# One node tile instead of five in the last dispatch, a fifth early dispatch, and two smaller edits

**Profiler page.** How to read it: one execution, slowest core, us unless ns; L and a number is a source line. 1 busy time by engine, 2 the same in 40 slices (tenths; PEclk the granted TensorE clock), 3 DMA queues, 4 the chain that set the end, 5 groups by cost and what they waited for, 6 DMA issues and landing times.

```text
span 1014.2 us, 19439 instructions
## 1 busy us (share of the span) xinstructions
PE 838.1 (83%) x4834; PEld 722.9 (71%) x4835; DVE 507.6 (50%) x1798; ACT 323.0 (32%) x744; POOL 555.5 (55%) x586
## 2 busy tenths in 40 slices
PE   4887899877787877668999999994269999999994
PEld 2444677666576666547888888883269898999994
DVE  4674344687878787865455444443212223222221
ACT  2443222244442434223222222222023333434341
POOL 4453777777777676677777777765311212112221
PEclk9999999999988888988999999997579999999998
DMA  8877643333434243264666666665124342524221
GB/s 285 357 322 299 212 119 107 106 104 103 132 104 125 90 128 91 96 261 137 193 193 198 191 223 224 213 197 172 71 53 119 96 138 57 177 37 120 37 37 21
DMA packets 57491, 150.75 MB, mean 149 GB/s; under 512 B 11495, under 2 KB 34535, under 8 KB 49416
## 3 DMA queue, kind: packets, MB, share of 16 engines
q0 software_dynamic: 29120, 65.45, 24.8%
q1 hardware_dynamic: 22336, 44.64, 12.4%
q10 hardware_dynamic: 5960, 39.80, 10.2%
HBM read 105.70 MB, written 44.15 MB: 148 GB/s over the span
## 4 chain that ended last, share of the span: by engine, by line
PE 52%; DVE 17%; issue 9%; POOL 6%; DVEq 5%; DMA 5%; ACTq 2%; ACT 1%; SPq 1%; POOLq 0%
PE banks L1076 16%; PE banks L1068 16%; PE banks L869 8%; PE banks L827 4%; POOL ys L530 3%; DVE oh L1289 3%; PE banks L894 2%; DVE scratch L1357 2%; DVE scratch L1383 2%; POOL expert_rows L510 2%; DMA ln2b<-in_vecs 1%; DVEq L1275 1%; DMA out<-scratch,toki 1%; DVEq L1282 1%; PE banks L1055 1%
## 5 line engine op out<-in xcount | busy, mean ns | idle before, releaser
L530 POOL DMA_INDIRECT ys<-rel_messages,idx x392 | 376.1, 960 | 140.0 <-issue 128.0
L750 ACT ACTIVATE ys<-banks,eb1T 128x128 f32<-128x128 f32 x432 | 155.4, 367 | 348.0 <-PE banks L1068 323.4
L869 PE MATMUL banks<-ys,oh 128*128 128x256 f32 x784 | 204.7, 408 | 40.9 <-DVE oh L1289 40.9
L869 PEld LDWEIGHTS banks<-ys,oh 128*128 128x128 f32 x784 | 152.5, 203 | 72.8 <-issue 53.0
L580 POOL DMA_INDIRECT out<-scratch,toki x34 | 52.7, 1549 | 210.7 <-DVEq L1748 210.7
L1289 DVE TENSOR_SCALAR oh<-iota,dstf,ew 128x128 f32 x392 | 110.9, 363 | 36.9 <-DVE wsel L1629 12.1
L1068 PE MATMUL banks<-ys,xnT 128*128 128x128 f32 x896 | 111.0, 283 | 7.7 <-ACT ys L750 6.4
L1068 PEld LDWEIGHTS banks<-ys,xnT 128*128 128x128 f32 x896 | 108.1, 198 | 10.6 <-ACT ys L750 7.7
L1068 PE MATMUL banks<-ys,xn 128*128 128x128 f32 x832 | 100.0, 277 | 6.3 <-ACT ys L750 6.3
L1068 PEld LDWEIGHTS banks<-ys,xn 128*128 128x128 f32 x832 | 96.9, 192 | 8.7 <-ACT ys L750 7.8
L1076 PE MATMUL banks<-xnT,ys 128*128 128x256 f32 x448 | 101.6, 380 | 0.0
(11 more groups left out here) (218 smaller groups left out, 938.2 us busy)
## 6 DMA issues: line engine op xcount, KB each, us to landing
rel_messages<-ys SPq DMA_DIRECT2D x24, 1024.0 KB, 4.5
xnT<-in_ew ACTq DMA_DIRECT2D x18, 1024.0 KB, 6.5
xn<-in_ew ACTq DMA_DIRECT2D x18, 1024.0 KB, 7.3
ys<-expert_rows SPq DMA_DIRECT2D x56, 132.0 KB, 2.5
ys<-rel_messages,idx POOLq DMA_INDIRECT x392
out<-acc SPq DMA_DIRECT2D x5, 640.0 KB, 3.6
acc<-in_x SPq DMA_DIRECT2D x1, 1280.0 KB, 14.9
expert_rows<-padrows SPq DMA_DIRECT2D x9, 132.0 KB, 1.8
```

Source lines behind the costliest of these rows:

```text
L530: pool.indirect_dma_start(out=ring[:, q % SL, j, :], out_offset=None, in_=y_dram[:, :], in_offset=bass.IndirectOffsetOnAxis(ap=idx[:, c:c ...
L750: act.activation(h[:, m, :], up_banks[m % UB][:, m // UB * P:m // UB * P + P], ACT.Gelu, bias=eb1T[:, bass.ds(e, 1), m:m + 1].rearrange("p ...
L869: mm = pe.matmul(banks[:, bass.ds(p % 2, 1), 0:C], oh[:, k % 2, j, :], ring[:, slot, j, :] if isinstance(slot, int) else ring[:, bass.ds(s ...
```

**Timings so far.**

| what | value |
|---|---|
| median of 3 runs | 1016.36 us (1013.79 to 1020.42) |
| profiled execution | 1015.92 us |
| span in the profile | 1014.2 us |
| TensorE busy | 838.1 us (83%) |
| POOL busy | 555.5 us (55%) |
| VectorE, ScalarE busy | 507.6 us, 323.0 us |
| mean granted clock of TensorE | 0.936 of full |
| last fold of edges on VectorE ends (timeline) | 691.8 us |
| TensorE busy from 697 to 741 us (44 us) | 9.0 us |

**Computes.**

```python
xn = _layernorm(x)
x = x + gnn(xn, src, dst, edge_type, edge_weight) + mix(xn)   # messages summed over edges; linear attention + MLP
xf = _layernorm(x)
top_w, top_i = top_k(xf @ Wg + bg, 2)
top_w = softmax(top_w)
for e in range(8):
    h = gelu(xf @ W1[e] + b1[e])
    x = x + w_dense[:, e:e + 1] * (h @ W2[e] + b2[e])
```

**Change tried.** The early dispatches are now given by first tile, number of tiles and place. The fourth (tiles 5 to 9) stays at step 0, and a fifth, of tiles 1 to 4, is taken in at step 11. The loop behind the steps takes one tile a turn, tile 0, in buffers of its own, and its square root is made by ScalarE (with a reciprocal on VectorE) instead of POOL's power. POOL sends the fourth and fifth dispatch's rows between the additions that end the steps. SyncE loads the eight counts with one load, not eight. The last step's result is made behind the counts.

```diff
-DISPATCH = ((4, 5), (3, 8), (2, 10), (1, None))
+DISPATCH = ((20, 5, 5), (15, 5, 8), (10, 5, 10), (5, 5, 0), (1, 4, 11))
+ROUND_D = 3
...
             sp.wait_ge(counts_ready, 3)
+            filled = [sp.alloc_register(f"sp_filled{e}") for e in range(X)]
+            sp.load(filled, counti[0:1, 0:X])
             for e in range(X):
-                n = sp.value_load(counti[0:1, e:e + 1], min_val=0, max_val=NP)
+                n = sp.snap(filled[e], min_val=0, max_val=NP)
                 sp.dma_start(slot_dram[bass.ds(n + e * CAP, P), :], padrows[:, :]).then_inc(pads_sent, 16)
...
-                if q == window_group(LAST_D) + 3:
-                    deviation(LAST_D)
+                for d in range(ROUND_D, EARLY_D):
+                    if q == window_group(d) + (3 if d == ROUND_D else SL - 1):
+                        deviation(d)
...
-            for n in range((NG - EARLY - LEAD) // BLK, STEPS - 1):
+            for k, n in enumerate(range((NG - EARLY - LEAD) // BLK, STEPS - 1)):
+                scatter(ROUND_D + k)
                 add(n)
-
-            scatter(LAST_D)
...
-            with pool.Fori(0, pool.snap(cnt, min_val=1, max_val=NT // LG)) as k:
-                pool.wait_ge(var_ready, k + (EARLY_D + 1))
-                pool.tensor_tensor(rs3, var3, minus_half[:, :], ALU.pow).then_inc(rs_ready, 1)
+            with pool.Fori(0, pool.snap(cnt, min_val=1, max_val=NT)) as k:
                 pool.wait_ge(slots_ready, k + (EARLY_D + 1))
...
+            act.activation(table_use[:, :], eps[:, :], ACT.Sqrt)
             act.load(cnt, latei[0:1, 0:1])
-            with act.Fori(0, act.snap(cnt, min_val=1, max_val=NT // LG)) as i:
-                d = i + EARLY_D
-                scale_rows(d, EARLY_D % 2)
-                for b in range(3):
-                    turned(d, b, to=xfT_after)
-                halved(d)
+            with act.Fori(0, act.snap(cnt, min_val=1, max_val=NT)) as i:
+                act.wait_ge(var_ready, i + (EARLY_D + 1))
+                act.activation(rs3[:, 0:1], var3[:, 0:1], ACT.Sqrt).then_inc(dev3, 1)
+                act.wait_ge(rs_ready, i + (EARLY_D + 1))
+                act.wait_ge(rows_centered, i + (EARLY_D + 1))
+                row = rows_late[:, 0, 0:C]
+                act.activation(row, row, ACT.Copy, scale=rs3[:, 0:1]).then_inc(rows_ready, 1)
+                act.activation(table_use[:, :], eps[:, :], ACT.Gelu)
...
-            early_result(STEPS - 1, e)
-            assert ch_m.n == STEPS * M_STEPS
             alone(dve)
             dve.engine_nop().then_inc(total_made, 1)
...
             dve.tensor_copy(basei[:, :], basef).then_inc(counts_ready, 1)
+            early_result(STEPS - 1, e)
```

More of the change, by code:

```diff
@@ L59 @@
 RK = 2
-DISPATCH = ((4, 5), (3, 8), (2, 10), (1, None))
+DISPATCH = ((20, 5, 5), (15, 5, 8), (10, 5, 10), (5, 5, 0), (1, 4, 11))
+ROUND_D = 3
 EARLY_D = len(DISPATCH)
-LAST_D = EARLY_D - 1
+SENT = [sum(n for _, n, _ in DISPATCH[:d]) for d in range(EARLY_D + 1)]
+PARTS = [sum((n + 1) // 2 for _, n, _ in DISPATCH[:d]) for d in range(EARLY_D + 1)]
 SCRATCH = 6800
@@ L402, in store_group @@
             def store_group(d):
-                g = DISPATCH[d][0]
+                t, n, _ = DISPATCH[d]
                 sp.wait_ge(settled, d + 1)
-                sp.dma_start(out_v[:, g * LG:(g + 1) * LG, :], acc[:, g * LG:(g + 1) * LG, :]).then_inc(out_stored, 16)
-            for d in range(LAST_D):
+                sp.dma_start(out_v[:, t:t + n, :], acc[:, t:t + n, :]).then_inc(out_stored, 16)
+            for d in range(ROUND_D):
                 store_group(d)
@@ L508, in scatter @@
                 for c in range(2):
-                    for j in range(LG):
+                    for j in range(DISPATCH[d][1]):
                         pool.indirect_dma_start(
@@ L557, in _ @@
                 for c in range(2):
[L558 to L563, removed]
+                    pool.indirect_dma_start(
+                        out=slot_dram[:, :],
+                        out_offset=bass.IndirectOffsetOnAxis(ap=sloti_late[:, c, :], axis=0),
+                        in_=rows_late[:, 0, :], in_offset=None).then_inc(rows_sent, 16)
+                pool.wait_ge(rows_sent, k * 32 + 16 * 2 * (SENT[EARLY_D] + 1))
                 alone(pool)
@@ L669, in hidden, with scale_rows, turned @@
                        .then_inc(h_ready, 1)
-            def scale_rows(d, b=None):
+            def scale_rows(d):
                 act.wait_ge(rs_ready, d + 1)
                 act.wait_ge(rows_centered, d + 1)
-                for j in range(LG):
-                    row = rows[:, d % 2 if b is None else b, j, 0:C]
+                for j in range(DISPATCH[d][1]):
+                    row = rows[:, d % 2, j, 0:C]
                     act.activation(row, row, ACT.Copy, scale=rs3[:, j:j + 1]).then_inc(rows_ready, 1)
[L678 to L682, removed]
+            def turned(d, k, to=xfT):
+                n = min(2, DISPATCH[d][1] - 2 * k)
+                act.wait_ge(rows_turned, PARTS[d] + (k + 1))
+                act.activation(to[:, 2 * k:2 * k + n].rearrange("p j c n -> p (j c n)"), turn_bank[:, 0:n * C],
                                ACT.Copy).then_inc(rowsT_ready, 1)
@@ L709, in _ @@
             for i in range(ROUNDS + 2):
-                stage = [i - r if r is not None else None for _, r in DISPATCH]
+                stage = [i - r for _, _, r in DISPATCH[:ROUND_D]]
                 if i == ROUNDS + 1:
@@ L759, in _ @@
                 gelus(e, n, 0)
[L760 to L768, removed]
+                for d in range(ROUND_D, EARLY_D):
+                    at = n - DISPATCH[d][2]
+                    if at == 1:
+                        scale_rows(d)
+                    if at == 2:
+                        turned(d, 0, to=xfT_after)
+                        turned(d, 1, to=xfT_after)
+                    if at == 3 and DISPATCH[d][1] > 4:
+                        turned(d, 2, to=xfT_after)
+                    if at == 4:
+                        halved(d)
                 if n % VT == VT - 1:
@@ L943, in mix_y, with rows_turn @@
                 last.then_inc(y_made, 1)
[L946 to L950, removed]
+            def rows_turn(d, k):
+                if k:
+                    pe.wait_ge(rowsT_ready, PARTS[d] + k)
+                for j in range(2 * k, min(2 * k + 2, DISPATCH[d][1])):
+                    pe.wait_ge(rows_ready, SENT[d] + (j + 1))
                     for c in range(CC):
                         o = (j % 2 * CC + c) * P
-                        last = pe.transpose(bank[:, o:o + P],
-                                            rows[:, d % 2 if b is None else b, j, c * P:(c + 1) * P], ident[:, :])
+                        last = pe.transpose(turn_bank[:, o:o + P], rows[:, d % 2, j, c * P:(c + 1) * P], ident[:, :])
                 last.then_inc(rows_turned, 1)
             def gate(d, of=xfT):
-                pe.wait_ge(rowsT_ready, 3 * d + 3)
-                for j in range(LG):
+                pe.wait_ge(rowsT_ready, PARTS[d + 1])
+                for j in range(DISPATCH[d][1]):
                     for c in range(CC):
@@ L963, in gate, with ranks @@
                 last.then_inc(logits_made, 1)
+            def ranks(bank, n):
+                pe.matmul(bank[:, 0:n * X], upper[:, :], both[:, 0:n, :].rearrange("p j e -> p (j e)"), start=True, stop=False)
+                pe.matmul(bank[:, 0:n * X], ones[:, :], before[:, LG - n:LG, :].rearrange("p j e -> p (j e)"),
+                          start=False, stop=True).then_inc(rank_made, 1)
             def rank(d, bank=turn_bank, with_total=False):
@@ L968, in rank @@
                     total(bank)
-                pe.matmul(bank[:, 0:LG * X], upper[:, :], both.rearrange("p j e -> p (j e)"), start=True, stop=False)
-                pe.matmul(bank[:, 0:LG * X], ones[:, :], before[:, 0:LG, :].rearrange("p j e -> p (j e)"),
-                          start=False, stop=True).then_inc(rank_made, 1)
+                ranks(bank, DISPATCH[d][1])
             def total(bank):
@@ L1017, in _ @@
                     pe.wait_ge(kvr_ready, 1)
-                for d in range(LAST_D):
+                for d in range(ROUND_D):
                     if stage[d] == 3:
                         pe.wait_ge(stats2, tiles_mixed(i - 2))
-                        rank(d, y_bank, with_total=(d == LAST_D - 1))
+                        rank(d, y_bank, with_total=(d == ROUND_D - 1))
                 if i < ROUNDS:
@@ L1106, in _ @@
                 group(q)
[L1107 to L1114, removed]
+                for d in range(ROUND_D, EARLY_D):
+                    at = n - DISPATCH[d][2]
+                    if at == 2:
+                        if d > ROUND_D:
+                            pe.wait_ge(placed, d)
+                        rows_turn(d, 0)
+                    if at == 3 and DISPATCH[d][1] > 4:
+                        rows_turn(d, 2)
+                    if at == 4:
+                        gate(d, xfT_after)
```

(105 more changed lines are left out.)

115 lines of the change are left out of this document (61 added, 54 removed).

**Effect.** Faster: a run takes 1.1% less time than it did.

The changed kernel took 1005.41 us (median of 4 runs, 1003.80 to 1006.17) where the kernel before took 1015.50 (4 runs, 1013.79 to 1020.42). The ratio is 0.9894, with a 95% interval of 0.9876 to 0.9913: 10 us, or 1.1%, faster.

What follows compares the result with a forecast made beforehand. It took the bound where the change acts to be TensorE's wait, set by POOL, for the last five-tile dispatch. +4 us in the steps and -23 behind them save about 18, giving 998 us, range 991 to 1007.

Steps and rivals of the forecast that it cites:

- The last edges end about 4 us later: In the steps: the joined four-tile dispatch adds about 3.7 us of TensorE work, so the last edges end about 4 us later.
- The gate and the ranks: In the steps: gate at four fifths of 2.29 us; transposes and ranks bring TensorE's added work to about 3.7 us.
- The time behind the steps: From last edges to first expert tile: 23 us less, with TensorE starting at 722 to 726 instead of 742.4.
- POOL's queue of eighteen scatters and two additions: Around the steps' end: ten scatters (12.5 us), an addition, eight scatters (10.1 us) and an addition, ending at about 710.
- the one-tile chain: Behind the steps: no longer needs POOL, starts near 697, takes an estimated 10 to 12 us, ready near 708.
- The square root on ScalarE: Behind the steps: the one-tile chain no longer needs POOL and is ready near 708.
- The pad stores: At the dispatch's end: eight stores, 9.20 us before, now behind everything; at 5 to 9 us they land at 718 to 722.
- The strongest other side: In the late loop: early mask false, 25 turns at some 15 us each, about 1350 us; slower by over 1%: 0.04.

**Why the prediction was right on the whole, and where its steps were not.**

The forecast was 998 us, with a range of 991 to 1007; 1005.4 was measured. The direction was right. The gain was forecast as 18 us and was 10, because one term of the sum was far too small: the steps were to take 4 us more and took 14.4. That the time still lay in the range is in part luck. The range reached 9 us above the forecast, less than the 10.4 by which this term was short, and a gap behind the steps that closed by 21.1 instead of 23 us did not make it up; the profiled execution of the changed kernel had ended step 1 4.4 us sooner than that of the kernel before, which the change did not bring.

**Main cause of the outcome.** Tiles 1 to 4 went from the dispatch behind the last edges into the steps, and so the time in which TensorE waits between the last step and the first tile of the expert loop fell from 48.5 to 27.4 us. (About 3 of these 21.1 us come from loading the counts at once: with eight loads again it was 30.4 us.) Against them the steps became 14.4 us longer, and 8.4 of that were not the dispatch's work: ScalarE stood 11.45 us behind a power that POOL carried out at 617.75 us although its input was there at 588.1. With nothing changed but that power four edge groups earlier, steps 12 and 13 fell from 31.77 to 23.64 us and steps 10 to 13 from 57.69 to 49.29; with it one group later, steps 10 to 13 rose to 63.68.

**"The last edges end about 4 us later" is the step that failed.** The steps were priced by TensorE's added work alone (gate, transposes, ranks: 3.7 us), and they took 14.4 us more. The power was counted too, but only as one more instruction of POOL; which engine stands behind it, and at what time POOL comes to it, was not asked. Both times could be read from the timeline of the kernel before. Step 12 begins on TensorE behind the first of these rows, ScalarE is done with that step's tile at the end of the second, and the third is POOL's addition that follows this very place in its order:

```profile
603.25 0.28 PE L1080 MATMUL banks<-zeros 128*128 128x1 f32 x2
...
606.69 2.15 ACT L750 ACTIVATE ys<-banks,eb1T 128x128 f32<-128x128 f32 x5 [0.38 <-PE banks L1068]
...
620.31 1.62 POOL L520 DMA_INDIRECT out<-scratch,toki  x1 [0.30 <-issue]
```

From 608.8 to 620.3 it is 11.5 us, and ScalarE's wait was 11.45. Seen in parts, with the ends of pairs of steps: +3.1 in steps 10 and 11, +9.0 in 12 and 13, +1.75 in 14 and 15 (the gate), +0.5 in 16 and 17 (the ranks). The gate and the ranks were forecast well. The first two parts are better taken together, 12.1 us. In two other executions with the same code in the steps, steps 10 and 11 took 28.1 and 28.7 us and not 25.9, yet steps 10 to 13 took 57.6 and 57.7 against 57.7: POOL came to the power at about the same time (618.9 us against 617.75), and that set the end of step 13, whatever had been lost ahead of it. With the power earlier, 3.7 of the 12.1 us were left: 2.9 in steps 10 and 11, and 0.9 in 12 and 13, which hold the transposes. The steps then took 5.9 us more than before, and with the store of the four tiles left out as well 4.4, close to the 3.7 forecast.

**The window**, that is, the mean and variance of the four tiles on VectorE and the store of their rows. Nothing was put down for it. Once the power no longer stands in the way it costs 2.9 us. VectorE's next fold of edges waited 1.41 us for the store, and without that store TensorE's wait for the selection matrix fell from 2.61 to 1.16 us. In the changed kernel as it stands the late power hides this cost.

**The time behind the steps came out nearly as forecast, but not for the reasons given.** Forecast were 24 to 28 us from the end of the steps to TensorE's start, and it was 27.4. The prediction took POOL's queue of eighteen scatters and two additions, ending near 710, as the limit. It ended at 707.8. But the steps ended 6 us later than forecast, even though they had begun 4.4 us sooner, so the one-tile chain started at 703.1 and not near 697, and it took 15.3 us up to its first scatter where 10 to 12 were estimated. The estimate had left out that the square root makes ScalarE load tables, for it and for gelu again: three loads of 1.28 us each, so at most 3.8 of the 15.3 us. TensorE started at 731.3 and not at 722 to 726; with the power of the four tiles earlier it started at 725.5.

**The square root on ScalarE** was told as what frees the chain from POOL. With a power on POOL in its place the time from the end of the steps to the first pad store was the same 17.02 us, so this part of the change was worth nothing in the changed kernel, where the steps end late and POOL is free soon after them. It need not stay so. With the four-tile power earlier ScalarE scaled tile 0's rows well before POOL was through with its queue: the scaling began at 702.45 and POOL's last addition ended at 708.46. There the square root on ScalarE may be worth about 6 us, an estimate from these two times; no run has both.

**The pad stores** were forecast to end the dispatch, with 5 to 9 us of issue. They did, with 4.1 us. Loaded one by one again, the counts made TensorE start 3.0 us later after the first store (2.6 to 4.2 with all traces taken in); in the kernel before, the one load alone gave 1015.96 against 1016.32 us, nothing, since row scatters landed behind the pad stores there.

**The strongest other side**, a false early mask and 25 turns of the loop, did not come: the trace has one turn.

**Not tested by itself** is the last part of the change, that the last step's result is made behind the counts; what it brought is within the 21.1 us.

**What to carry to other kernels.**

When work is threaded into a pipelined loop, price not only its busy time on the bounding engine but each of its hand-overs: for every wait, write down when the producer, in its own order and at its own pace, reaches the instruction, and what the consumer has queued behind the wait. A 1.26 us instruction on an engine that is busy for 56% of the span cost 8.4 us because it stood in the wrong place of that engine's order. Losses ahead of such a wait do not add to it: what was lost sooner was waited for less, so parts are to be added up only after a run has taken the wait out. When a gap is shortened, look for what ends second: here the pad stores, hidden before, became the path, and a part of the change that was worth nothing alone (one load of the counts) was worth 3 us beside the other.

**What the runs showed of the hardware.**

A stop can cost more than its own length. After an idle time of 5.45 us TensorE ran at the lower of its two levels (1.2 instead of 2.4 GHz). The windows of the changed kernel (start:end, length, busy us and count of PE, PEld, DVE, ACT and POOL, granted clock, DMA share, GB/s) show it:

```profile
602.00:615.00 13.00, 12.13 (x77) 11.05 (x76) 5.72 (x20) 2.72 (x8) 10.04 (x10) 1.00 0.81 271
615.00:621.00 6.00, 0.61 (x6) 0.42 (x4) 2.05 (x9) 1.95 (x6) 5.03 (x5) 0.85 0.25 74
621.00:626.00 5.00, 4.94 (x22) 4.85 (x23) 0.00 (x0) 2.26 (x8) 3.88 (x4) 0.50 0.52 105
626.00:633.00 7.00, 7.00 (x39) 6.20 (x38) 2.50 (x8) 1.29 (x3) 5.51 (x5) 1.00 0.40 115
```

The clock was 1.00 before the stop, 0.50 for the 5 us after it and 1.00 again behind them, so some 2 us of the 8.4 are the twenty matmuls that took 4.63 us instead of 2.50.

Every table load of ScalarE took 1.28 us, and the table for the square root was loaded twice: at 705.03 for the use ahead of the loop that was to have it ready, and again at 706.53 for the first use in the loop. With a power on POOL in place of the square root, and without the two uses that go with it, all three loads are gone from this stretch. The Trainium skill, in "ScalarE activation tables: per-element evaluation and per-set limits", section "Table sets in the compiler and the runtime", says that the back end places the table loads per block; the trace agrees with it, since the first use inside the loop got a load of its own. The Trainium skill, in "ScalarE: Activation LUTs", section "What ACT_TABLE_LOAD costs", gives about 1283 ns for the load, which the 1.28 us here confirm, and about 1380 ns of drain with it, 2.66 us for a switch. This trace shows no such drain: the row at 708.90 follows an activation that ended at 708.88, and the next activation began at 710.19, so the switch took 1.31 us.
